# Softmax attention: q and k turned by DMA instead of TensorE, and 3 PSUM banks for the exponentials' scores, 4 for the maxima's

## The edit

TensorE's 48 transposes of a window and ScalarE's six copies of them go. SyncE issues four DMA transposes a window instead: q's upper half after the maxima of that half, q's lower half after its maxima, and k and q of the image being prepared. `qT` and `kT` become one tile `qkT`, and `qkv`, `left` and `parts` get another order of axes, so that each side is contiguous; GpSimd and VectorE work on the same numbers of elements as before. TensorE waits for the DMA at a window's first maxima (`turned`), at its first score (`turned_low`) and at score 32 (`turned_high`). Of the seven banks of the two rings, four now serve the maxima and three the exponentials.

```diff
 ER = 8
 QKV = 3 * C
 FIRST, LAST = -2, B
-S_BANKS, K_BANKS = 4, 3
+S_BANKS, K_BANKS = 3, 4
 EXPS = 2 * J * H
 GROUPS = EXPS // H
 PAIRS = J * 2 * 2
 RING = 8
 
-S_MISC = {3: ("xlT", "attT"), 4: ("qkv0",), 5: ("qkv1",), 6: ("high",), 7: ("xl4T",), 8: ("route",),
-          9: ("experts0", "experts1"), 10: ("experts2", "experts3"), 11: ("low",), 12: ("k0",), 13: ("k1",), 14: ("q0",),
-          15: ("q1",)}
+S_MISC = {3: ("xlT", "attT"), 4: ("qkv0",), 5: ("qkv1",), 7: ("xl4T",), 8: ("route",),
+          9: ("experts0", "experts1"), 10: ("experts2", "experts3")}
 K_MISC = {2: ("o1",), 4: ("proj",), 11: ("o0",)}
 
 CHOICE_MISC = {FIRST + 1: {1: ("cP",), 4: ("cQ",), 6: ("cD",), 14: ("cH0", "cH1", "cH2", "cH3")},
                FIRST + 2: {1: ("cO",), 5: ("cU",), 8: ("cS0",), 12: ("cS1",)}}
-S_MISC_TOGETHER = {3: ("xlT",), 4: ("qkv0",), 5: ("qkv1",), 11: ("low",), 15: ("k0", "k1", "q0", "q1")}
-FIRST_NEXT = frozenset(("prep", "next"))
-ROLE = {"xlT": "prep", "attT": "prev", "high": "own", "qkv0": "prep", "qkv1": "prep", "low": "next", "xl4T": "prev",
+ROLE = {"xlT": "prep", "attT": "prev", "qkv0": "prep", "qkv1": "prep", "xl4T": "prev",
         "route": "prev", "experts0": "prev", "experts1": "prev", "experts2": "prev", "experts3": "prev",
-        "k0": "prep", "k1": "prep", "q0": "prep", "q1": "prep", "o0": "own", "o1": "prev", "proj": "prev"}
+        "o0": "own", "o1": "prev", "proj": "prev"}
 
 
...
-        qkv = sb("qkv", [P, J, QKV])
-        left = sb("left", [P, J, 2 * C])
-        parts = sb("parts", [P, 3, J, 2, H, SLOTS, D], BF16)
-        qT = sb("qT", [P, 3, 2, S], BF16)
-        kT = sb("kT", [P, 3, 2, S], BF16)
+        qkv = sb("qkv", [P, 3, J, C])
+        left = sb("left", [P, 2, J, C])
+        parts = sb("parts", [P, 3, 2, J, H, SLOTS, D], BF16)
+        qkT = sb("qkT", [P, 3, 2, J, 2, P], BF16)
...
+        turned, turned_low, turned_high = sem("turned"), sem("turned_low"), sem("turned_high")
...
+            def turn(slot, side, js, signal):
+                source = parts[:, slot, side, js, :, :, :].rearrange("p j h s d -> p (j h s d)")
+                sp.dma_start_transpose(qkT[:, slot, side, js, :, :].rearrange("p j g t -> p (j g) t"),
+                                       source).then_inc(signal, 16)
+
             def body(win):
+                if "own" in win.on:
+                    sp.wait_ge(shift_made, 2 * win.w + 2)
+                    turn(win.slot("own"), 0, slice(J // 2, J), turned_high)
                 if win.stores:
                     store(win.image("prev") - 1)
+                if "next" in win.on:
+                    sp.wait_ge(shift_made, 2 * win.image("next") + 1)
+                    turn(win.slot("next"), 0, slice(0, J // 2), turned_low)
+                if "prep" in win.on:
+                    q = win.image("prep")
+                    if q == 0:
+                        sp.wait_ge(ones_made, 6)
+                    sp.wait_ge(split_step, 4 * q + 4)
+                    sp.wait_ge(spread_made, 7 * q + 7)
+                    wait(sp, s_made, win.s0)
+                    for side in (1, 0):
+                        turn(win.slot("prep"), side, slice(0, J), turned)
...
                         wait(act, spread_made, 7 * q)
                         wait(act, v_made, q)
-                    take(f"qkv{a}", qkv[:, 4 * a:4 * a + 4, :].rearrange("p j c -> p (j c)"), tile(f"qkv{a}")[:, 0:4 * QKV])
-
-                def copy_turned(name, out):
-                    take(name, out, s16(win.s[name][1]))
-
-                def copy_shifted(name, slot, half):
-                    take(name, qT[:, slot, :, half * HALF:(half + 1) * HALF],
-                         s16(win.s[name][1]).rearrange("p (g q) -> p g q", g=2))
+                    take(f"qkv{a}", qkv[:, :, 4 * a:4 * a + 4, :].rearrange("p k r c -> p r k c"),
...
                 def score(n):
                     qc, kb, h = UNITS[n]
                     rows = slice(64 * (h % 2), 64 * (h % 2) + 64)
-                    pe.matmul(seat(n)[:, :], kT[rows, win.slot("own"), h // 2, kb * P:(kb + 1) * P],
-                              qT[rows, win.slot("own"), h // 2, qc * HALF:(qc + 1) * HALF],
+                    if n == 0:
+                        arrived(turned_low, 16 * (o + 1))
+                    elif n == EXPS // 2:
+                        arrived(turned_high, 16 * (o + 1))
+                    pe.matmul(seat(n)[:, :].rearrange("p (j t) -> p j t", t=P), qkT[rows, win.slot("own"), 1, kb, h // 2, :],
+                              qkT[rows, win.slot("own"), 0, qc * J // 2:(qc + 1) * J // 2, h // 2, :],
                               start=True, stop=True).then_inc(s_made, 1)
 
...
                     slot = win.slot("next")
                     rows = slice(64 * r, 64 * r + 64)
-                    pe.matmul(free_bank((m, r))[:, :], qT[rows, slot, g, j * P:(j + 1) * P],
-                              kT[rows, slot, g, half * HALF:(half + 1) * HALF], start=True, stop=True).then_inc(k_made, 1)
+                    pe.matmul(free_bank((m, r))[:, :].rearrange("p (j t) -> p j t", t=P), qkT[rows, slot, 0, j, g, :],
+                              qkT[rows, slot, 1, half * J // 2:(half + 1) * J // 2, g, :],
+                              start=True, stop=True).then_inc(k_made, 1)
 
...
                         if "next" in win.on:
-                            arrived(s_used, win.settled)
+                            arrived(turned, 32 * (nx + 1))
...
-                def turn_parts(name, side, g):
-                    if name == "k0":
-                        pe.wait_ge(split_step, 4 * q + 4)
-                        pe.wait_ge(ones_made, 6)
-                        arrived(spread_made, 7 * q + 7)
-                    bank, slot = seat(name), win.slot("prep")
-                    for j in range(J):
-                        ins = pe.transpose(bank[:, :].bitcast(BF16)[:, j * P:(j + 1) * P],
-                                           parts[:, slot, j, side, 2 * g:2 * g + 2, :, :].rearrange("p h s d -> p (h s d)"),
-                                           ident16[:, :])
-                    ins.then_inc(s_made, 1)
-
-                def turn_shifted(name, i, slot, high):
-                    arrived(shift_made, 2 * i + high + 1)
-                    bank = seat(name)
-                    for g in range(2):
-                        for jj in range(J // 2):
-                            ins = pe.transpose(bank[:, :].bitcast(BF16)[:, g * HALF + jj * P:g * HALF + (jj + 1) * P],
-                                               parts[:, slot, high * J // 2 + jj, 0, 2 * g:2 * g + 2, :, :]
-                                               .rearrange("p h s d -> p (h s d)"), ident16[:, :])
-                    ins.then_inc(s_made, 1)
 
...
```

More of the change, by code:

```diff
@@ L1600, in misc @@
 def misc(table, a, on):
-    if table is S_MISC and on == FIRST_NEXT:
-        table = S_MISC_TOGETHER
     return [name for name in table.get(a, ()) if ROLE[name] in on]
@@ L1831, in image @@
             return ap[i:i + 1, :, :].rearrange("b (j p) c -> p (b j) c", p=P)
-        def s16(bank):
-            return p_s[bank][:, :].bitcast(BF16)
         @block.sync
@@ L1858, in clear @@
                 for u in range(3):
-                    pool.memset(parts[:, u, :, 1, :, SHIFT, 0:3], 1.0).then_inc(ones_made, 1)
+                    pool.memset(parts[:, u, 1, :, :, SHIFT, 0:3], 1.0).then_inc(ones_made, 1)
                     pool.memset(v_pad[:, u, :, :, D:D + 1], 1.0).then_inc(ones_made, 1)
             def both(u, s):
-                return parts[:, u, :, :, :, s, :].rearrange("p j a h d -> p j (a h) d")
+                return parts[:, u, :, :, :, s, :].rearrange("p a j h d -> p (a j h) d")
             def slot(u, s, side):
-                return parts[:, u, :, side, :, s, :]
+                return parts[:, u, side, :, :, s, :]
             def shift_parts(i, u, high):
@@ L1880, in part @@
                 def part(k):
-                    return parts[:, u, js, 0, :, SHIFT, k]
+                    return parts[:, u, 0, js, :, SHIFT, k]
                 pool.wait_ge(shift_max, 2 * i + high + 1)
@@ L1907, in split_first @@
                 q, u = win.image("prep"), win.slot("prep")
-                qk = qkv[:, :, 0:2 * C].rearrange("p j (a d) -> p j a d", d=D)
-                rest = left[:, :, :].rearrange("p j (a d) -> p j a d", d=D)
+                qk = qkv[:, 0:2, :, :].rearrange("p a j (h d) -> p (a j h) d", d=D)
+                rest = left[:, :, :, :].rearrange("p a j (h d) -> p (a j h) d", d=D)
                 pool.wait_ge(split_step, 4 * q + 1)
@@ L1926, in split_second @@
                         pool.tensor_copy(slot(u, s, side), slot(u, 3, side)).then_inc(spread_made, 1)
-                pool.memset(parts[:, u, :, 0, :, SHIFT, 0:3], 0.0).then_inc(spread_made, 1)
+                pool.memset(parts[:, u, 0, :, :, SHIFT, 0:3], 0.0).then_inc(spread_made, 1)
                 wait(pool, summed, 16 * (q - 2))
@@ L1930, in split_second @@
```

(25 more changed lines are left out.)

## The computation

```python
def _L3_attn_ref(x, W_qkv, b_qkv, W_proj, b_proj):
    E, H, D = 32, 4, 8
    b, n, e = x.shape
    qkv = (x @ W_qkv + b_qkv).reshape(b, n, H, D, 3)
    q, k, v = jnp.transpose(qkv, (4, 0, 2, 1, 3))
    scores = jnp.einsum('bhnd,bhmd->bhnm', q, k) * scale
    att = jax.nn.softmax(scores, axis=-1)
    out = jnp.einsum('bhnm,bhmd->bhnd', att, v)
    ...
t = t + _L3_attn_ref(_ln_t(t), ...)
t = t + _L3_ffn_ref(_ln_t(t), ...)
```

## Where the time went without the edit

| | |
|---|---|
| three runs | 961.92, 965.47, 969.38 us, median 965.47 |
| profiled execution | 965.39 us, its slowest core's span 963.8 us |
| busy, share of the span | TensorE 78%, VectorE 72%, ScalarE 65%, GpSimd 43% |
| chain that ended last | TensorE 34%, VectorE 9%, issue 6%, ScalarE 3% |
| a window (ScalarE's first copy into d_qkv in two windows) | 641.75 and 694.56 us, 52.8 us apart |

### Profiler output for the unedited kernel

The page is one execution under the profiler, slowest core; times in us unless marked ns, Lnnn a source line. Parts: engine busy times, 40 slices in busy tenths (PEclk is TensorE's granted clock), DMA queues, the critical chain, the costliest instruction groups (busy, mean ns, idle before and its releaser), DMA issues.

```text
span 963.8 us, 20146 instructions; the slowest of 8 cores (955.0 to 963.8 us)
## 1 busy us (share of the span) xinstructions
PE 756.1 (78%) x5820; PEld 314.7 (33%) x5820; DVE 696.4 (72%) x1289; ACT 621.9 (65%) x974; POOL 412.1 (43%) x543
## 2 busy tenths in 40 slices
PE   1439268789888988655788999999999989898973
PEld 1323133334424433253415233333333323322221
DVE  6445356897888766644795889888898989888123
ACT  1333149788888789801114787878888888877861
POOL 7420555866767765514121204333435353413131
PEclk9999569889999999965565999999999999999995
DMA  8600154022022020000000000000000000000000
GB/s 256 191 2 22 34 98 101 2 51 50 2 50 46 1 45 2 1 1 1 0 1 1 2 1 2 2 7 2 7 2 6 2 6 2 7 1 1 7 7 5
DMA packets 61604, 24.72 MB, mean 26 GB/s; under 512 B 55788, under 2 KB 58621, under 8 KB 61501
## 3 DMA queue, kind: packets, MB, share of 16 engines
q1 hardware_dynamic: 60907, 23.38, 10.4%
q10 hardware_dynamic: 594, 0.05, 0.0%
HBM read 12.94 MB, written 2.10 MB: 16 GB/s over the span
## 4 chain that ended last, share of the span: by engine, by line
PE 34%; DVE 9%; issue 6%; ACT 3%; POOL 2%; DVEq 0%; POOLq 0%; ACTq 0%
PE d_p_o L2097 10%; PE d_p_s L2082 7%; PE d_p_k L2109 7%; DVE d_peaks L2281 6%; PE d_p_s L2198 2%; ACT d_wt L1973 2%; PE d_p_s L2070 1%; PE d_p_s L2156 1%; PE d_p_s L2146 1%; POOL d_rstd L1900 1%; PE d_p_s L2137 1%; PE d_p_k L820 1%; PE d_p_k L2131 1%; ACT d_answers L1969 0%; PE d_p_s L2166 0%
## 5 line engine op out<-in xcount | busy, mean ns | idle before, releaser
L2281 DVE TENSOR_REDUCE d_peaks<-d_p_k 128x1 f32<-128x512 f32 x512 | 322.8, 682 | 36.9 <-PE d_p_k L2109 34.3
L1973 ACT ACTIVATE d_wt<-d_p_s 128x512 f32<-128x512 f32 x512 | 277.5, 612 | 57.6 <-PE d_p_s L2082 56.5
L2109 PE MATMUL d_p_k<-d_kT,d_qT 64*128 64x512 bf16 x512 | 176.7, 404 | 29.2 <-DVE d_peaks L2281 24.3
L2082 PE MATMUL d_p_s<-d_qT,d_kT 64*128 64x512 bf16 x512 | 163.7, 385 | 1.1
L1116 ACT ACTIVATE b_wt<-b_sq 128x2048 f32<-128x2048 f32 (+3 forms) x96 | 140.6, 1489 | 10.9 <-PE b_p_o L1198 10.1
L2097 PE MATMUL d_p_o<-d_wt,d_v_pad 128*32 128x512 f32 x1024 | 137.8, 610 | 3.8 <-ACT d_o_sb L1978 3.2
L1024 POOL TENSOR_TENSOR b_sq<-b_sq 128x1024 f32<-128x1024 f32 (+1 forms) x64 | 110.7, 1750 | 54.9 <-DVE b_sq L1350 54.9
L1100 ACT ACTIVATE b_sq<-b_p_s 128x1024 f32<-128x1024 f32 (+2 forms) x128 | 93.4, 764 | 38.2 <-PE b_p_s L1185 36.7
L1198 PE MATMUL b_p_o<-b_wt,b_v_pad 128*32 128x512 f32 (+3 forms) x768 | 90.2, 545 | 0.4 <-ACT b_wt L1116 0.4
L1350 DVE TENSOR_TENSOR b_sq<-b_p_s,bc_tri 128x1024 f32<-128x1024 f32 (+1 forms) x64 | 67.8, 1085 | 31.3 <-PE b_p_s L1185 30.5
L1185 PE MATMUL b_p_s<-b_qkT 64*128 64x512 bf16 (+3 forms) x384 | 65.4, 351 | 30.6 <-DVE b_sq L1350 24.8
(11 more groups left out here) (304 smaller groups left out, 1148.4 us busy)
## 6 DMA issues: line engine op xcount, KB each, us to landing
a_w<-in_L_conv_W SPq DMA_DIRECT2D x16, 512.0 KB, 13.9
a_xt<-in_x SPq DMA_DIRECT2D x4, 256.0 KB, 6.0
t<-a_rows SPq DMA_DIRECT2D x4, 256.0 KB, 3.1
b_x_in<-t SPq DMA_DIRECT2D x8, 128.0 KB, 3.0
out<-d_result SPq DMA_DIRECT2D x8, 128.0 KB, 2.3
bc_hankel<-in_pos_ext SPq DMA_DIRECT2D x1, 512.0 KB, 10.7
bias_whole<-in_b_late SPq DMA_DIRECT2D x1, 456.0 KB, 5.7
bias_whole<-in_b_silu SPq DMA_DIRECT2D x1, 288.0 KB, 11.1
```

The lines of the kernel that those rows point to most:

```text
L1973: act.activation(wt[:, n % RING, :], tile(n)[:, :], ACT.Exp, scale=SCALE).then_inc(s_used, 1)
L2082: pe.matmul(seat(n)[:, :], kT[rows, win.slot("own"), h // 2, kb * P:(kb + 1) * P], qT[rows, win.slot("own"), h // 2, qc * HALF:(qc + 1) * ...
L2109: pe.matmul(free_bank((m, r))[:, :], qT[rows, slot, g, j * P:(j + 1) * P], kT[rows, slot, g, half * HALF:(half + 1) * HALF], start=True, s ...
L2281: dve.tensor_reduce(peaks[:, m, r:r + 1], bank((m, r))[:, :], X, ALU.max).then_inc(k_used, 1)
```

## On the chip

Run time went up by 1.0%.

The kernel with the change takes 971.39 us (median of 4 runs, 970.92 to 979.24), the kernel before 967.42 us on the same chips. The ratio is 1.0105, 95% interval 1.0071 to 1.0140: about 1% slower, where 2% faster was forecast.

The account below looks back on a forecast made before the run. The prediction took the loop between TensorE and VectorE as the bound, with VectorE becoming the one limit. Its terms summed as 965.5 - 3.3 x 6.5 - 1 + 1 + 2 = 946 us, range 934 to 960.

Parts of the forecast that it names:

- The limit was the loop between TensorE and VectorE, and a fourth bank for the maxima loosens it: Attention windows: four score tiles ahead of the sums, about 2.5 us of VectorE work, leave about 1 of 4.3 us waiting.
- The first window with maxima saves 1 us and a DMA transpose costs the start 1 us: Layer's start: a little saved in the first maxima window, about 1 us paid for a DMA transpose; terms -1 and +1.
- Each of the six or seven full windows saves 3.3 us: Full attention windows: VectorE becomes the one limit, saving about 3.3 us each, 20 to 23 us in all.
- Three banks for the exponentials' scores cost about 2 us, in the last window only: Last window, where VectorE isn't the limit: each score waits for the exponential three before it, costing about 2 us.
- Taking 48 transposes and six copies off a window relieves TensorE and ScalarE: Each window: TensorE loses 48 transposes, ScalarE six copies of about 1.03 us, some 6 of its 45 us.
- The DMA transposes land in time: Last third of a window: four transposes, about 16 us if serial, land before they are waited for, with small margin.
- The rival by which the transposes queue up and make the change slower: Window starts: last pair lands some 5 us late, TensorE waits each time, about 980 us; slower by over 1% given 0.07.

## Afterwards

### Why the prediction was wrong

The main cause of the 1% loss is the ring of PSUM banks for the exponentials' scores, which went from four to three. With three, the two groups of a window that put two experts' tiles through that ring make TensorE wait for ScalarE in the middle of a group, and everything behind it in TensorE's queue, the maxima's scores for VectorE too, comes later: 10.44 us instead of 7.7 for the two groups, in each of seven windows, 7 x 2.7 = 19 us before anything is given back. The two groups behind them give back 1.45 us, and in the net windows 1 to 6 took 9.9 us more and the last one 6.2 us, against the 10 us that the start and the first window gained. The kernel before with only the banks changed took 978.28 us (ratio 1.0159) and had the same two groups at 5.22 and 5.31 us; with only the transposes moved to the DMA it took 956.70 us (0.9944) and had them at 3.56 and 4.17. The changed kernel with the four experts' tiles put one to a group, each waiting for its own bank alone, took 947.63 us (0.9812). Whether it is the spreading or the end of the wait for two banks at once that heals it was not tested.

Point by point:

- **The limit was the loop between TensorE and VectorE, and a fourth bank for the maxima loosens it.** Right, where nothing else stands in the way. Groups that hold no other tiles than scores, maxima and sums after the change, such as 6 and 15, fell from 2.79 to 2.53 us, and the first window of exponentials, which has no image to end and so no experts, fell from 50.43 to 45.89 us, 4.5 us where 3.3 was forecast for a full window. It took both halves of the change: the fourth bank alone brought that window to 49.13 us, the moved transposes alone to 50.06.
- **The first window with maxima saves 1 us and a DMA transpose costs the start 1 us.** Both terms were mis-sized, and to the kernel's favour. The first maxima's matmul came 16.2 us after the layer's first matmul instead of 15.9, so the start paid 0.3 us; from the layer's first matmul to the first sums it took 73.4 us instead of 80.1, so 6.7 us were saved where the two terms summed to nothing.
- **Each of the six or seven full windows saves 3.3 us.** This failed. Windows 1 to 6 each became 1.2 to 2.0 us longer. With the experts' tiles one to a group, window 2 took 50.82 us, so 2.0 us saved, and VectorE's wait for scores fell to 14.0 us in the run, 1.8 us a window with maxima; the forecast had it at 1 us.
- **Three banks for the exponentials' scores cost about 2 us, in the last window only.** This is the step that failed, and it carries the error. It weighed the ring in groups with scores alone, where a score waits for the exponential three before it, and never walked through the groups in which other tiles take seats in the same ring. In groups 9 and 10 it costs 2.7 us a window. In the last window too it was mis-sized: 42.51 us instead of 36.31 for 14 groups, 6.2 us, and 7.7 us against the 34.85 us of the cores on which the clock of the kernel before did not fall there. There even a group without extra tiles takes 2.52 us against 1.96, because the fourth score of a group waits for the first exponential before the sums can start. TensorE's and ScalarE's rows of one such group, after the change:

```profile
929.81 0.60 PE L2083 MATMUL d_p_s<-d_qkT 64*128 64x512 bf16 x3
930.29 2.06 ACT L1984 ACTIVATE d_wt<-d_p_s 128x512 f32<-128x512 f32 x4 [0.46 <-PE d_p_s L2083]
...
931.03 0.37 PE L2083 MATMUL d_p_s<-d_qkT 64*128 64x512 bf16 x1 [0.62 <-ACT d_wt L1984]
...
931.34 1.06 PE L2098 MATMUL d_p_o<-d_wt,d_v_pad 128*32 128x512 f32 x8
```

  and before it, where four scores fit ahead of the sums and nothing waits:

```profile
925.49 1.10 PE L2082 MATMUL d_p_s<-d_qT,d_kT 64*128 64x512 bf16 x4
...
926.53 1.07 PE L2097 MATMUL d_p_o<-d_wt,d_v_pad 128*32 128x512 f32 x8
```

- **Taking 48 transposes and six copies off a window relieves TensorE and ScalarE.** It does, but it was worth nothing by itself in a full window: 52.78 us with the transposes alone moved, 52.86 before. In the stretch from 570 to 730 us TensorE's wait for VectorE grew from 5.7 to 15.8 us instead. The transposes had run in time that TensorE would have waited for a bank of the maxima. Moved alone they paid mainly where nothing covered them, ahead of the first sums (75.8 us from the layer's first matmul instead of 80.1), and by 0.4 us in the last window. Together with the fourth bank for the maxima, which shortens the wait behind which they had run, they paid more: with three banks for the exponentials' scores and four for the maxima's, the first window of exponentials took 49.13 us with the transposes on TensorE and 45.89 with the DMA's. The Trainium skill, "VectorE: DVE Perf Modes", section on the three transpose paths, gives 390 ns for a 128x128 bf16 transpose by TensorE and 1309 ns by DMA, so by that page the move makes each transpose slower. Here the row of one such transpose by TensorE lasts 219 ns (median of 256), and eight together took 0.62 us. No row here times a single tile by DMA: a whole DMA transpose, of 8 or 16 such tiles, landed in 3.8 us. In a full window no wait of TensorE ended with the DMA's landing.
- **The DMA transposes land in time.** Right. In window 3 the last three were issued between 701.90 and 707.04 us, no transpose of the run took longer than 4.9 us to land, and VectorE's first reduction of the next window began at 727.84. Once in the run TensorE waited for them, 11.5 us at the very start, most of which the kernel before spent there as well, on the splitting of q and k and its own transposes: the first maxima's matmul came 16.2 us after the layer's first matmul, against 15.9 us before. The rival by which the transposes queue up and make the change slower did not happen, though the change was slower.

The Trainium skill, "Perfetto Trace Analysis", section on matmuls, says that independent matmul groups should rotate through different PSUM banks so that their evacuation overlaps the next group's matmuls. The runs agree: with the transposes on the DMA, a fourth bank for the maxima took a group without extra tiles from 2.79 to 2.53 us. The two rings of this kernel share seven banks, though, and the bank given to one was taken from the other (7.7 to 10.44 us for two groups).

### What to carry to other kernels

Before taking a bank from a ring, walk the ring's whole order through the fullest group, not the emptiest: for each tile ask which tile gave it its bank and whether that one has been read by then. Two extra tiles in one group can turn a good split into a loss, and giving each a group and a wait of its own can turn it back, 971 against 948 us here. And work taken off an engine that then waits for a buffer gains nothing by itself (52.78 against 52.86 us a window here): look first for what the freed time will wait for, and judge the move together with the buffer. Last, before a difference of one stage is put down to a change, compare the clock of that stage on every core: 1.5 us of the last window's difference here were the clock's.

### What the runs showed of the hardware that was not expected

TensorE's granted clock fell to its lower level for about 4 us in windows 3, 4 and 5 of the changed kernel's profiled core; the others had three to five such falls in windows 1 to 5, except core 2, which had none. The rows of one fall (last three columns: the clock, the DMA's share, GB/s):

```profile
718.00:720.00 2.00, 1.08 (x9) 0.29 (x6) 1.77 (x5) 1.25 (x3) 0.01 (x1) 1.00 0.01 4
720.00:722.00 2.00, 2.00 (x13) 0.31 (x14) 2.00 (x4) 0.60 (x1) 2.00 (x1) 0.59 0.00 0
722.00:724.00 2.00, 2.00 (x12) 0.57 (x12) 1.94 (x4) 1.74 (x4) 1.86 (x2) 0.56 0.00 0
724.00:726.00 2.00, 1.81 (x16) 0.40 (x8) 1.66 (x4) 1.24 (x3) 2.00 (x1) 1.00 0.00 0
```

TensorE was busy for 1.08 of the 2 us ahead of the fall, while the clock of the kernel before held 1.00 from 560 to 800 us. A reading of 0.5 is the level of 1.2 GHz, and group 14 took 3.5 us there against 2.83 in windows without a fall, about 2 us over the three. That is not the cause of the loss: core 2, without a fall, took 323.4 us for windows 1 to 6, against 324.9 on the profiled core and 315.0 before the change. With the banks alone changed the clock read 1.00 over the same 240 us and these windows took 326.3 us.

The fall that cost most is in the last window of that kernel with the banks alone changed. On the profiled core TensorE was busy for 0.95 of the 2 us ahead of it, the clock then read 0.50 to 0.51 for 10 us with TensorE busy for 9.6 of them, and group 10 took 6.78 us there, 5.22 where the clock held. The moved transposes put 12.5 MB more through the DMA queues (37.24 against 24.72 MB), and neither VectorE's reduction (681 against 682 ns) nor ScalarE's exponential (600 against 612 ns) took longer for it.
